# Composed convolution weights and a fused FFN on eight cores: other output tiles for the third composing steps, taps sent from two queues, a third weight piece behind them, and idle products in another place

## The chip, the cores and the metric

The kernel runs on all 8 cores of one Trainium2 chip. Each core takes 16 of the 128 samples and runs the same program; no core waits for another. The metric is the device time of the slowest core, in microseconds (us). TensorE (PE) has two clock levels here, 1.2 and 2.4 GHz; a matrix product in 32-bit floats leaves two records in the trace.

## The reference

Two blocks follow one another. Each computes `x = x + ffn(cond(x, cond_512))` on x of shape (128, 32, 512).

```python
def _layer(x, style, w, b, mw, mb, typ):
    s = style @ mw.T + mb
    weight = SCALE * w * s[:, None, :, None]
    demod = lax.rsqrt(jnp.sum(weight * weight, axis=(2, 3)) + EPS)
    weight = weight * demod[:, :, None, None]
    # 'same': conv 3; 'upsample': transposed conv stride 2, then blur;
    # 'same': conv 3; 'downsample': blur, then conv stride 2
```

`cond` runs four such layers (TYPES = same, upsample, same, downsample), all linear in x for a given style. The first block's FFN is silu(gate) * up with 1376 hidden units over the 512 positions, the second's a per-head up, exact gelu and down for 16 heads on permuted positions.

## The kernel before, in words

Because the four layers are linear, the kernel composes their weights into one convolution per sample, with 12 taps that span 12 positions. It then convolves once (`convolve`, L946), and computes the outermost positions apart in a small network (`net_products`, `net_values`).

The opening. A style product (L378) gives the modulation of all layers. `first_sums` (L397) sums the squares that one layer's demodulation needs, a chain over ACT and DVE makes the first factor from it, and DVE writes the seed of block 0 (L616). Meanwhile PE computes the second lifts (L423, L432), which ACT copies out of PSUM (`keep_lifts`, L442), and all demodulation sums (`style_sums`, L388). Between these stand idle products (`keep_warm`, L1137, 128 moving columns of zeros); `WARM_UPS` says how many stand at each place.

Composing. Per block (L = 0, 1) and half of the samples (hh = 0, 1) there are three steps, numbered n = 0 to 5 in `STEPS`. In each, `step` and `step_end` on PE multiply the last result by a lifted weight matrix, and `keep` on DVE scales the product into SBUF (L710; the third step writes the taps, L708). The third step makes 9 output tiles of 32 rows out of 7 input tiles (h2a, 4 tiles, and h2b, 4 tiles, one of them in both): three products of 128 output rows (L658 to L660), two of them summed into one bank, and one product of 32 rows (L681).

Then the taps. `shift_taps` (L726) copies them with six DMAs per half to five other windows and row groups, 960 KB per half; the first convolution of a half waits for all six. SyncE (SP) issues them, behind the loads of three weight pieces (`load_piece`, 768 KB each). SP, ACT and POOL each run their own list in order; so do PE and DVE. The lists are written out by hand in `build`, so each engine's order is the order of the calls in its block.

The later part. PE convolves block 0, adds the edges (L955), computes the last third step of block 1 (n = 5), then the 11 gate and up pieces and the down products (L1025 to L1027), and then block 1 in the same manner.

Of the kernel before, what the change touches and what calls it, by code (L numbers as in the profile page):

```python
# [18 lines left out]
F32 = mybir.dt.float32  # L19
# [3 lines left out]
ACT = mybir.ActivationFunctionType  # L23
# [3 lines left out]
P = 128  # L27
J = 4
# [75 lines left out]
LIFT3B = LIFT3A + 5 * CH  # L104
LIFT_COLS = LIFT3B + 8 * CH

# [14 lines left out]
class Sems:  # L121


    def __init__(self, ctx, nc, L):
# [15 lines left out]
        self.kept = sem("kept")  # L140
        self.taps_in = [sem(f"taps_in{hh}") for hh in range(2)]
# [51 lines left out]
def build(nc, d, out):  # L193
# [4 lines left out]
    with ExitStack() as top:  # L198
# [15 lines left out]
        zero_made = top.enter_context(nc.semaphore("zero_made"))  # L214
# [47 lines left out]
        zero_raw = sb("zero_raw", [P, 512])  # L262
# [27 lines left out]
        with ExitStack() as early:  # L290
# [13 lines left out]
            lift2w = [sb(f"lift2w_{L}", [P, TL, CH], F32, early) for L in range(BLOCKS)]  # L304
            second_seed = sb("second_seed", [P, TOK], F32, early)
# [11 lines left out]
        lift3b = [t[:, LIFT3B:LIFT_COLS] for t in lifts]  # L317
# [174 lines left out]
        def style_root(act, b, first):  # L492
            act.wait_ge(eps_ready, 1)
            act.wait_ge(prods, 2 if first else 3)
            src, dst = (b[:, 0:TB], first_dj[:]) if first else (by_layer(b), dj[:])
# [138 lines left out]
        def step(pe, L, n):  # L634
# [17 lines left out]
            if st == 2:  # L652
# [19 lines left out]
        def step_end(pe, L, n):  # L672
# [7 lines left out]
            else:  # L680
                last = MM(b[own, 0:HN], lift3a[L][:, P:P + CH], h2a[:, half], start=True, stop=True)  # L681
            last.then_inc(sems[L].lifted, 1)

        def keep(dve, L, n):
# [14 lines left out]
            if st == 1:  # L699
                dve.wait_ge(layer_factors, L + 1)  # L700
            if st == 2:
# [4 lines left out]
            for dst, src, at, r in tiles:  # L706
                if st == 2:
                    last = V.tensor_tensor(dst[:, half], src[r, at:at + HN], last_scale[L][r, half], ALU.mult)  # L708
                else:
# [3 lines left out]
            last.then_inc(X.kept, 1)  # L713

# [915 lines left out]
```

## Time and profile before

| | us |
|---|---|
| median of 3 runs (175.53 to 177.0) | 175.6 |
| the profiled execution's own time | 174.66 |
| its span on the slowest core, core 0 | 172.8 |
| spans of all cores | 169.7 to 172.8 |
| busy on core 0: PE / DVE / ACT / POOL | 166.2 / 76.2 / 54.6 / 72.4 |

The span runs from the first to the last instruction of one core. The profiled execution took 174.66 us, 1.86 us more than its longest span; the spans are what the rows below add up to. PE is busy for 96% of the span, and it carries 93% of the chain that ended last. A busy PE isn't yet a PE at its peak: a record's length also holds the pipeline's depth, so the distance of two starts is the better measure of what a product costs.

### The profile page before, as it was taken

How to read it: one execution, taken by the hardware profiler on the slowest of the kernel's cores; microseconds unless marked ns; L12 is line 12 of the kernel's file. 1: busy time of each engine (PE TensorE's matmuls, PEld its weight loads, DVE VectorE, ACT ScalarE, POOL GpSimd, SP SyncE). 2: the span in 40 equal slices, each digit the busy share in tenths (PEclk: the TensorE clock that was granted, in tenths of full speed). 3: DMA queues.
4: the chain of work that ended last, by engine and by line, in shares of the span. 5: the costliest groups of instructions: out<-in, count | busy, mean ns of one | idle time of the engine just before them, and what ended most of it. 6: DMA issues, size and time to landing. Idle time of an engine off the chain costs nothing.

```text
span 172.8 us, 2505 instructions; the slowest of 8 cores (169.7 to 172.8 us)
## 1 busy us (share of the span) xinstructions
PE 166.2 (96%) x940; PEld 136.1 (79%) x940; DVE 76.2 (44%) x187; ACT 54.6 (32%) x101; POOL 72.4 (42%) x81
## 2 busy tenths in 40 slices
PE   7999999999999999999999999999999999999980
PEld 7988777989788888888888888888888899967410
DVE  7826379256504430404040943404354474583540
ACT  4116369305115314327131323010600000617640
POOL 5935840029924385381625627960020000260063
PEclk9999999999999999999999999999999999999997
DMA  2898968934599975315050000000026416462023
GB/s 81 154 259 211 295 222 229 253 125 137 152 231 312 241 251 185 113 69 186 0 182 0 0 0 0 4 0 0 0 92 179 120 44 168 131 165 82 0 98 145
DMA packets 15243, 22.10 MB, mean 128 GB/s; under 512 B 1952, under 2 KB 10656, under 8 KB 14976
## 3 DMA queue, kind: packets, MB, share of 16 engines
q1 hardware_dynamic: 10912, 13.07, 27.0%
q10 hardware_dynamic: 3680, 6.78, 12.9%
q0 software_dynamic: 640, 2.10, 3.7%
q8 instruction: 7, 0.11, 0.3%
q14 instruction: 4, 0.03, 0.1%
HBM read 14.87 MB, written 3.15 MB: 104 GB/s over the span
## 4 chain that ended last, share of the span: by engine, by line
PE 93%; DVE 1%; ACT 1%; POOL 1%; issue 1%; POOLq 1%
PE bank L1027 16%; PE bank L1026 16%; PE bank L1025 16%; PE bank L946 11%; PE bank L1275 5%; PE bank L752 4%; PE bank L1137 3%; PE bank L1290 2%; PE bank L649 2%; PE bank L650 2%; PE bank L423 2%; PE bank L644 1%; ACT z_hi L967 1%; PE bank L1306 1%; POOL out_y L1129 1%; PE bank L658 1%
## 5 line engine op out<-in xcount | busy, mean ns | idle before, releaser
L1021 POOL TENSOR_TENSOR u_lo<-raw,u_hi 128x1024 fp32r<-128x1024 f32 (+1 forms) x11 | 25.8, 2346 | 44.1 <-ACT d_hi L1015 30.0
L1025 PE MATMUL bank<-z_hi,u_hi 128*128 128x512 f32 x80 | 31.1, 389 | 0.0
L1026 PE MATMUL bank<-z_lo,u_hi 128*128 128x512 f32 x80 | 31.1, 389 | 0.0
L1027 PE MATMUL bank<-z_hi,u_lo 128*128 128x512 f32 x80 | 31.1, 389 | 0.0
L1442 DVE TENSOR_TENSOR hid<-hid,bank 128x512 f32<-128x512 f32 (+1 forms) x11 | 7.6, 687 | 47.3 <-PE bank L1027 47.3
L946 PE MATMUL bank<-taps,xin 128*126 128x128 f32 (+1 forms) x192 | 23.4, 275 | 0.0
L946 PEld LDWEIGHTS bank<-taps,xin 128*126 128x126 f32 (+1 forms) x192 | 22.4, 190 | 0.7 <-issue 0.4
L1359 ACT ACTIVATE hid<-bank 128x512 f32<-128x512 f32 (+1 forms) x11 | 6.6, 598 | 38.1 <-PE bank L1027 33.5
L1026 PEld LDWEIGHTS bank<-z_lo,u_hi 128*128 128x128 f32 x80 | 15.0, 188 | 3.1
L1025 PEld LDWEIGHTS bank<-z_hi,u_hi 128*128 128x128 f32 x80 | 15.0, 188 | 3.1
L1027 PEld LDWEIGHTS bank<-z_hi,u_lo 128*128 128x128 f32 x80 | 15.0, 188 | 3.1
L1025 PE MATMUL bank<-d_hi,hid_hi 128*128 128x512 f32 (+1 forms) x44 | 17.1, 390 | 0.0
L1026 PE MATMUL bank<-d_lo,hid_hi 128*128 128x512 f32 (+1 forms) x44 | 17.1, 390 | 0.0
L1027 PE MATMUL bank<-d_hi,hid_lo 128*128 128x512 f32 (+1 forms) x44 | 17.1, 389 | 0.0
L1015 ACT ACTIVATE u_hi<-raw 128x1024 fp32r<-128x1024 f32 (+2 forms) x12 | 11.5, 967 | 16.7 <-PE bank L1027 8.3
L1021 POOL TENSOR_TENSOR d_lo<-raw,d_hi 128x512 fp32r<-128x512 f32 (+1 forms) x11 | 14.3, 1302 | 0.0
L1124 POOL DMA_INDIRECT picked<-x_columns,pcol_i x4 | 4.0, 1008 | 23.7 <-DMA x_columns<-columns 22.8
L912 ACT ACTIVATE rows<-bank 6x512 fp32r<-6x512 f32 x4 | 2.4, 588 | 29.7 <-PE bank L773 29.6
L1380 ACT ACTIVATE hid<-bank 128x512 f32<-128x512 f32 x16 | 8.3, 602 | 6.6 <-PE bank L1290 6.6
L1026 PEld LDWEIGHTS bank<-d_lo,hid_hi 128*128 128x128 f32 (+1 forms) x44 | 8.3, 188 | 1.7
L1025 PEld LDWEIGHTS bank<-d_hi,hid_hi 128*128 128x128 f32 (+1 forms) x44 | 8.3, 188 | 1.7
L1027 PEld LDWEIGHTS bank<-d_hi,hid_lo 128*128 128x128 f32 (+1 forms) x44 | 8.3, 188 | 1.7
(178 smaller groups left out, 248.9 us busy)
## 6 DMA issues: line engine op xcount, KB each, us to landing
raw<-in_gu ACTq DMA_DIRECT2D x7, 512.0 KB, 4.0
raw<-in_dn ACTq DMA_DIRECT2D x7, 256.0 KB, 4.5
raw<-in_gu SPq DMA_DIRECT2D x3, 512.0 KB, 7.5
taps<-taps SPq DMA_DIRECT2D x8, 192.0 KB, 3.5
taps<-taps SPq DMA_DIRECT2D x4, 288.0 KB, 3.5
xin<-in_xc SPq DMA_DIRECT2D x1, 1024.0 KB, 9.6
res<-in_xr SPq DMA_DIRECT2D x1, 1024.0 KB, 6.8
x_rows<-res SPq DMA_DIRECT2D x4, 256.0 KB, 2.3
```

The source lines that it names most:

```text
L752: last = MM(dst.rearrange("p g s n -> p (g s) n"), bd[:, l * KT + k, :], src.rearrange("p g s n -> p (g s) n"), start=(n == 0), stop=(n == ...
L946: last = MM(dst[0:n], xin[:, b, 1 + s:1 + s + n], taps[:, J * (1 - s):J * (2 - s), CH * b:CH * (b + 1)], start=(bb == 0 and s == 1), stop= ...
L1015: last = nc.scalar.activation(high, src, ACT.Copy)
L1021: last = G.tensor_tensor(low, src, high.bitcast(F32), ALU.subtract)
L1025: MM(dst, a_hi, b_hi, start=first, stop=False)
L1026: MM(dst, a_hi, b_lo, start=False, stop=False)
L1027: return MM(dst, a_lo, b_hi, start=False, stop=final)
L1137: MM(bank[1][:, 0:P], idle[:], idle[:], start=True, stop=True)
L1275: last = MM(perm_banks[part][:, own], gather[:, j, P * q:P * (q + 1)], (z_hi, z_lo)[part][:, j, own], start=(hh == 0 and j == 0), stop=(hh ...
L1359: nc.scalar.activation(hid[0:m, c % 2, :], pair(c)[0][0:m, :], ACT.Silu).then_inc(S.act_done, 1)
L1380: nc.scalar.activation(hid1[:, h, :], head_banks[h % len(head_banks)][:, :], ACT.Gelu).then_inc(N.act_done, 1)
L1442: V.tensor_tensor(gate[0:m], gate[0:m], up_rows[0:m, :], ALU.mult).then_inc(S.mul_done, 1)
```

## The change

Four edits, all in the part before and around the first convolution.

- First sums: `first_sums` takes all 128 columns of the squares (the others are zeros there), and the chain behind it reads columns 32 to 47. The four idle products that follow stand right behind it; the two single ones around `style_sums` are gone. The two halves' first steps stand next to each other, with the last second lifts behind both.
- Third steps: the 9 output tiles are cut as 4 from h2b alone, 4 from h2a alone, and 1 from three input tiles that lie in a new tile `h2c`. ACT copies h2c (`middle_taps`, 4 copies of 64 rows x 256 per block). One tile gets a part from either side, so DVE writes it twice: `keep` has four operations instead of three in these steps.
- Taps: of the six DMAs of block 0, SP issues three and ACT the other three. The third weight piece is loaded behind them, and ACT splits it (`piece_high`) after the first edge rows instead of before.
- Zeros: ACT fills `rows` from `idle` instead of from `zero_raw`, which POOL no longer makes.

```diff
         def first_sums(pe, b):

             own = slice(2 * CH, 3 * CH)
+            pe.wait_ge(squares_cleared, 1)
             pe.wait_ge(first_added, 2)
             pe.wait_ge(squared, 1)
-            MM(b[:, 0:TB], first_wsq[own].rearrange("p r o -> p (r o)"), sq[own, 0, 2, :], start=True, stop=True
-               ).then_inc(prods, 1)
+            MM(b[:, 0:ALL * TB], first_wsq[own].rearrange("p r o -> p (r o)"),
+               sq[own].rearrange("p q l n -> p (q l n)"), start=True, stop=True).then_inc(prods, 1)
...
 # step, st == 2
-                MM(a[:, 0:HN], lift3b[L][:, 0:P], h2b[:, half], start=True, stop=True)
-                MM(a[:, HN:2 * HN], lift3a[L][:, 0:P], h2a[:, half], start=True, stop=False)
-                MM(a[:, HN:2 * HN], lift3b[L][:, P:2 * P], h2b[:, half], start=False, stop=True)
+                MM(a[:, 0:HN], lift3b[L], h2b[:, half], start=True, stop=True)
+                MM(a[:, HN:2 * HN], lift3a[L], h2a[:, half], start=True, stop=True)
 # step_end
-                last = MM(b[own, 0:HN], lift3a[L][:, P:P + CH], h2a[:, half], start=True, stop=True)
+                pe.wait_ge(sems[L].middle, 2 * (hh + 1))
+                last = MM(b[own, 0:HN], lift3c[L], h2c[:, half], start=True, stop=True)
 # keep, st == 2
-                     2: ((h3[:, 0, :], a, 0, full), (h3[:, 1, :], a, HN, full), (h3[0:CH, 2, :], b, 0, own))}[st]
+                     2: ((h3[:, 1, :], a, HN, full), (h3[:, 0, :], a, 0, full), (h3[0:CH, 2, :], a, HN, slice(0, CH)),
+                         (h3[0:CH, 1, :], b, 0, own))}[st]
...
+        def middle_taps(act, L, hh):
+            half = slice(hh * HN, (hh + 1) * HN)
+            act.wait_ge(sems[L].kept, 3 + hh)
+            for own, src in ((slice(0, P // 2), h2b), (slice(P // 2, P), h2a)):
+                nc.scalar.activation(h2c[own, half], src[own, half], ACT.Copy).then_inc(sems[L].middle, 1)
...
 # SP
-                for c in range(RAWS):
+                for c in range(RAWS - 1):
                     load_piece(sp, c)
                 for hh in range(2):
-                    shift_taps(sp, 0, hh)
+                    shift_taps(sp, 0, hh, SHIFTS[0::2])
+                load_piece(sp, RAWS - 1)
                 sp.dma_start(res[:], d["xr"]).then_inc(S.res_in, 16)
...
 # PE
                 first_sums(pe, bank[6])
+                keep_warm(WARM_UPS[2])
                 second_lifts(pe, 0)
                 second_lifts(pe, 1)
-                keep_warm(WARM_UPS[2])
                 style_sums(pe, bank[5])
-                keep_warm(WARM_UPS[3])
-                step(pe, 0, 0)
-                step_end(pe, 0, 0)
+                for do in step, step_end:
+                    for hh in range(2):
+                        do(pe, 0, hh)
                 last_second_lifts(pe)
-                step(pe, 0, 1)
-                step_end(pe, 0, 1)
...
 # ACT
                 widen(act, 0)
+                middle_taps(act, 0, 0)
+                middle_taps(act, 0, 1)
                 group_factors(act)
...
-                for c in range(UBUFS):
+                shift_taps(act, 0, 0, SHIFTS[1::2])
+                piece_high(act, 0)
+                shift_taps(act, 0, 1, SHIFTS[1::2])
+                middle_taps(act, 1, 0)
+                middle_taps(act, 1, 1)
+                for c in range(1, UBUFS - 1):
                     piece_high(act, c)
                 rows_by_act(act, 0)
+                piece_high(act, UBUFS - 1)
                 z_high_parts(act, 0)
...
-WARM_UPS = (6, 3, 1, 1)
+WARM_UPS = (6, 3, 4)
```

PE, from the first sums to the second steps, before (bank0 and bank2 hold the two halves; the shape is output rows x moving columns):

```order
L1137 MATMUL bank1<-idle 128x128 x3
L397 MATMUL bank6<-sq,first_wsq 128x16 [waits squared,first_added]
L423 MATMUL bank3<-early_in,spread 128x64 [waits spread_ready,first_in]
...
L1137 MATMUL bank1<-idle 128x128
L388 MATMUL bank5<-sq,wsq 128x64 [waits squares_added,squared,squares_cleared]
...
L1137 MATMUL bank1<-idle 128x128
L644 MATMUL bank0<-h,lifts_0 128x256 [waits seed_0]
L678 MATMUL bank0<-h,lifts_0 128x256
...
L432 MATMUL bank7<-early_in,last_spread 32x64 x4
L644 MATMUL bank2<-h,lifts_0 128x256 [waits seed_0]
L678 MATMUL bank2<-h,lifts_0 128x256
```

and in the changed kernel:

```order
L1157 MATMUL bank1<-idle 128x128 x3
L401 MATMUL bank6<-sq,first_wsq 128x128 [waits squared,first_added,squares_cleared]
L1157 MATMUL bank1<-idle 128x128 x4
L427 MATMUL bank3<-early_in,spread 128x64 [waits spread_ready,first_in]
...
L391 MATMUL bank5<-sq,wsq 128x64 [waits squares_added,squared,squares_cleared]
...
L648 MATMUL bank0<-h,lifts_0 128x256 [waits seed_0]
L648 MATMUL bank2<-h,lifts_0 128x256 [waits seed_0]
L681 MATMUL bank0<-h,lifts_0 128x256
L681 MATMUL bank2<-h,lifts_0 128x256
...
L436 MATMUL bank7<-early_in,last_spread 32x64 x4
L653 MATMUL bank0<-h,lift2a_0 128x256 [waits lift2_0,kept_0]
```

The first sums went from 16 to 128 columns, four idle products moved up behind them, and the last second lifts now stand right ahead of the second step that reads them.

PE, from the third step of block 1's first half to the first convolution, before:

```order
L650 MATMUL bank5<-second_seed,lift2w_1 128x256
L658 MATMUL bank0<-h,lifts_1 128x256 [waits kept_0,kept_1]
L659 MATMUL bank0<-h,lifts_1 128x256
L660 MATMUL bank0<-h,lifts_1 128x256
L681 MATMUL bank1<-h,lifts_1 32x256
L946 MATMUL bank4<-taps,xin 128x128 [waits sides_cleared,x_in0_0,taps_in0_0]
```

and in the changed kernel:

```order
L654 MATMUL bank5<-second_seed,lift2w_1 128x256
L662 MATMUL bank0<-h,lifts_1 128x256 [waits kept_0,kept_1]
L663 MATMUL bank0<-h,lifts_1 128x256
L685 MATMUL bank1<-h2c,lifts_1 32x256 [waits middle_1]
L966 MATMUL bank4<-taps,xin 128x128 [waits sides_cleared,x_in0_0,taps_in0_0]
```

One product is gone, and the 32-row product waits for ACT's copy (`middle_1`) instead of for nothing.

ACT, from the group tables to the first two weight pieces, in the changed kernel (h2c is the new tile):

```order
L733 ACTIVATE h2c<-h 64x256 [waits kept_0]
L733 ACTIVATE h2c<-h 64x256
...
L588 ACTIVATE tg<-tab 32x64 [waits second_factors,tables,seed_factor_1,layer_factors]
...
L1362 ACTIVATE rows<-idle 128x512 [waits idle_ready]
...
L1366 ACT_TABLE_LOAD
...
L746 DMA taps<-taps 64x3x256 [waits kept_0,taps_cleared,taps_zeroed]
...
L1035 ACTIVATE u_hi<-raw 128x1024 [waits piece_in0_0]
...
L746 DMA taps<-taps 64x3x256 [waits kept_0,taps_cleared,taps_zeroed]
...
L733 ACTIVATE h2c<-h 64x256 [waits kept_1]
...
L733 ACTIVATE h2c<-h 64x256 [waits kept_1]
...
L1035 ACTIVATE u_hi<-raw 128x1024 [waits piece_in1_0]
```

Before, this stretch held only the tables, the fill of `rows`, the table load and the three pieces; the two groups of taps' DMAs and the eight copies are new there.

## Rows read from the trace of the kernel before

**Rows 1.** Cores: span and mean granted TensorE clock.

```profile
core 0: 172.8 us, clock 0.993
core 1: 172.0 us, clock 0.992
```

**Rows 2.** Timeline of core 0, PE, opening: start, length, engine, line, operation, count.

```profile
4.49 1.65 PE L1137 MATMUL bank<-idle 128*128 128x128 f32 x6
6.07 0.60 PE L397 MATMUL bank<-sq,first_wsq 32*128 32x16 f32 x2
6.60 2.82 PE L423 MATMUL bank<-early_in,spread 96*128 96x64 f32 x12
...
11.03 1.06 PE L644 MATMUL bank<-h,lifts 128*128 128x256 f32 x2
...
14.75 0.59 PE L649 MATMUL bank<-h,lift2a 128*128 128x256 f32 x2
```

**Rows 3.** The same of core 1.

```profile
4.48 1.34 PE L1137 MATMUL bank<-idle 128*128 128x128 f32 x6
...
9.00 0.70 PE L644 MATMUL bank<-h,lifts 128*128 128x256 f32 x2
...
10.06 0.75 PE L432 MATMUL bank<-early_in,last_spread 96*32 96x64 f32 x10
...
11.71 0.59 PE L649 MATMUL bank<-h,lift2a 128*128 128x256 f32 x2
```

**Rows 4.** Timeline of core 1, PE, ahead of the first convolution.

```profile
26.03 0.59 PE L659 MATMUL bank<-h,lifts 128*128 128x256 f32 x2
26.46 0.59 PE L660 MATMUL bank<-h,lifts 128*128 128x256 f32 x2
26.99 0.62 PE L681 MATMUL bank<-h,lifts 128*32 128x256 f32 x2
29.63 0.60 PE L946 MATMUL bank<-taps,xin 128*128 128x128 f32 x3 [2.02 <-DMA taps<-taps]
```

**Rows 5.** Timeline of core 0, PE, the first convolution.

```profile
30.59 2.92 PE L946 MATMUL bank<-taps,xin 128*128 128x128 f32 x24
```

**Rows 6.** Timeline of core 1, ACT.

```profile
10.84 0.30 ACT L442 ACTIVATE lift2w<-bank 32x160 f32<-32x160 f32 x1 [1.39 <-PE bank L432]
...
15.37 1.33 ACT L584 ACTIVATE tg<-tab 32x64 f32<-32x64 f32 x4
20.22 2.19 ACT L1342 ACTIVATE rows<-zero_raw 128x512 fp32r<-128x512 f32 x4 [3.52 <-POOL zero_raw L1102]
...
24.04 1.04 ACT L1015 ACTIVATE u_hi<-raw 128x1024 fp32r<-128x1024 f32 x1
```

**Rows 7.** Timeline of core 1, DVE: third step, block 1's first, its second.

```profile
18.73 1.07 DVE L708 TENSOR_TENSOR taps<-bank,last_scale 128x256 f32<-128x256 f32 x3 [1.15 <-PE bank L681]
20.35 0.42 DVE L710 TENSOR_TENSOR h<-bank,tab 128x256 f32<-128x256 f32 x1 [0.54 <-PE bank L678]
...
24.70 0.75 DVE L710 TENSOR_TENSOR h<-bank,tab 128x256 f32<-128x256 f32 x2
```

**Rows 8.** Timeline of core 1, POOL: the diagonal of block 1.

```profile
17.78 1.04 POOL L546 TENSOR_TENSOR diag<-early_in,last_parts 64x512 fp32r<-64x512 f32 x1
```

**Rows 9.** Timeline of core 0, ACT, later: an activation and a DMA issue (ACTq).

```profile
44.87 0.60 ACT L967 ACTIVATE z_hi<-bank 128x512 fp32r<-128x512 f32 x1 [1.78 <-PE bank L955]
44.87 0.33 ACTq L991 DMA_DIRECT2D raw<-in_gu  x1
```

**Rows 10.** DMA issues of core 1 about 14 us: destination, size, us to landing.

```profile
raw<-in_dn SPq DMA_DIRECT2D x1, 256.0 KB, 12.0
```

**Rows 11.** DMA issues of core 1 about 24 us.

```profile
taps<-taps SPq DMA_DIRECT2D x1, 64.0 KB, 6.0
```

**Rows 12.** Tile taps, core 1: DMA issues, ns min/median/max, first and last start.

```profile
L726 SPq DMA_DIRECT2D taps<-taps x24: 605/624/1008, 19.9 to 50.8; - x24
```

**Rows 13.** Windows of core 1: length, PE busy (records), PEclk, DMA share, GB/s.

```profile
24.20:29.60 5.40, 3.41 (x15) 1.00 1.04 233
```

More of the change, by code:

```diff
@@ L304, in build @@
             lift2w = [sb(f"lift2w_{L}", [P, TL, CH], F32, early) for L in range(BLOCKS)]
+            h2c = sb("h2c", [P, TOK], F32, early)
             second_seed = sb("second_seed", [P, TOK], F32, early)
@@ L316, in build @@
         lift3a = [t[:, LIFT3A:LIFT3B] for t in lifts]
-        lift3b = [t[:, LIFT3B:LIFT_COLS] for t in lifts]
+        lift3b = [t[:, LIFT3B:LIFT3C] for t in lifts]
+        lift3c = [t[:, LIFT3C:LIFT_COLS] for t in lifts]
         h = sb("h", [P, 4, TOK])
@@ L494, in style_root @@
             act.wait_ge(prods, 2 if first else 3)
[L495 removed]
+            src, dst = (b[:, 2 * TB:3 * TB], first_dj[:]) if first else (by_layer(b), dj[:])
             nc.scalar.activation(dst, src, ACT.Sqrt, bias=eps[:, 0:1]).then_inc(roots, 1)
@@ L704, in keep @@
             tiles = {0: ((h1a, a, 0, full), (h1b[L], a, HN, own)), 1: ((h2a, a, 0, full), (h2b, a, HN, full)),
-                     2: ((h3[:, 0, :], a, 0, full), (h3[:, 1, :], a, HN, full), (h3[0:CH, 2, :], b, 0, own))}[st]
+                     2: ((h3[:, 1, :], a, HN, full), (h3[:, 0, :], a, 0, full), (h3[0:CH, 2, :], a, HN, slice(0, CH)),
+                         (h3[0:CH, 1, :], b, 0, own))}[st]
             for dst, src, at, r in tiles:
+                if st == 2 and src is b:
+                    dve.wait_ge(X.outer, hh + 1)
                 if st == 2:
                     last = V.tensor_tensor(dst[:, half], src[r, at:at + HN], last_scale[L][r, half], ALU.mult)
+                    if at == HN and r == full:
+                        last.then_inc(X.outer, 1)
                 else:
@@ L1338, in _ @@
                 widen(act, 0)
+                middle_taps(act, 0, 0)
+                middle_taps(act, 0, 1)
                 group_factors(act)
-                act.wait_ge(zero_made, 1)
+                act.wait_ge(idle_ready, 1)
                 for g in range(SUBS):
-                    nc.scalar.activation(rows[:, g, :], zero_raw[:], ACT.Copy)
+                    nc.scalar.activation(rows[:, g, :].rearrange("p (a n) -> p a n", n=P),
+                                         idle[:].unsqueeze(1).to_broadcast([P, 512 // P, P]), ACT.Copy)
                 act.wait_ge(const_in, 16)
                 nc.scalar.activation(pick[:], pick_raw, ACT.Copy).then_inc(consts, 1)
-                nc.scalar.activation(warm[:, 1:2], zero_raw[0:PICK_ROWS, 0:1], ACT.Silu)
-                for c in range(UBUFS):
+                nc.scalar.activation(warm[:, 1:2], idle[0:PICK_ROWS, 0:1], ACT.Silu)
+                shift_taps(act, 0, 0, SHIFTS[1::2])
[4 more added lines that the diff above has]
+                for c in range(1, UBUFS - 1):
                     piece_high(act, c)
                 rows_by_act(act, 0)
+                piece_high(act, UBUFS - 1)
                 z_high_parts(act, 0)
@@ L1368, in _ @@
                         piece_high(act, n)
-                nc.scalar.activation(warm[:, 2:3], zero_raw[0:PICK_ROWS, 0:1], ACT.Gelu)
+                nc.scalar.activation(warm[:, 2:3], idle[0:PICK_ROWS, 0:1], ACT.Gelu)
                 act.wait_ge(N.up_in, 16)
@@ L1544, in shared_layouts @@
                     lift3[la, :, u, :] = weights[0, :, :, k1]
-        lift3b = lift3[3:, :, :8].copy()
-        lift3b[0, :, 4:] = 0
+        lift3c = np.zeros((J, CH, CH), f)
+        for at, la in enumerate((3, 4, 2)):
+            lift3c[at] = lift3[la, :, 4]
         first[0:KT * CH, W2 + L * CH:W2 + (L + 1) * CH] = weights[1].transpose(2, 1, 0).reshape(KT * CH, CH)
```

17 lines of the change are left out of this document (10 added, 7 removed).

## The prediction

> **What bounds the kernel now.** I read the cores first: core 0 spans 172.8 us and core 1 172.0, at nearly the same mean granted clock [rows 1]. PE is busy almost throughout, so I looked for the point from which all cores run alike. It is the first convolution: core 0 starts it at 30.59 and has 142.2 us left [rows 1, 5], core 1 starts at 29.63 and has 142.4 left [rows 1, 4]. So the time is the start of the first convolution plus about 142.2, and two things set that start.
>
> On core 0 it is TensorE's clock. PEclk reads 1.00 there, but the records' lengths tell the level. The six records of idle products behind the style products take 1.65 us on core 0 and 1.34 on core 1 [rows 2, 3]: core 1 rises from 1.2 to 2.4 GHz among them, core 0 does not. Core 0 then runs a 16-column sum and twelve 64-column records, 2.82 us long, and its first seed product takes 1.06 (256 columns twice at 1.2 GHz) against 0.70 on core 1. Its second step starts at 14.75, core 1's at 11.71, 3.04 us apart [rows 2, 3]. Its rise lies in between, past the seed products. Core 7's rows are those of core 0; the other six rise as early as core 1.
>
> On core 1 it is the taps. PE has finished everything ahead of the convolution at 27.61 and waits 2.02 us for the taps' DMAs [rows 4]. The last of them, 64 KB issued about 23.6, takes 6.0 us [rows 11]; the DMA engines are fully busy at 233 GB/s [rows 13], and the third piece's last 256 KB, issued at 14.0, took 12.0, so they landed at 26 among the taps [rows 10].
>
> The median of the runs is 0.94 us above the profiled execution's own 174.66, whose longest span is 172.8. I sum against the span and come back to the 0.94 at the end.
>
> **The change part by part**, on core 1's rows first, with the clock risen.
>
> *Idle products and sums.* Core 1's seed product starts at 9.00 [rows 3], when the seed is ready, not when PE is. The wide first sums add at most 0.1, and four idle products there instead of two further down add 0.45; both end before 9.00. Cost 0, covered by DVE's chain to the seed; without that cover, 0.5.
>
> *Order of the first steps.* Between the last second lifts (10.06, 0.75 long) and the second step (11.71) stand two products today, under which ACT copies the lifts out in 0.30 [rows 3, 6]. Now nothing stands between. The last lifts start 0.86 later (two products of 0.43, by the distance of L659 and L660 [rows 4]), at 10.92, and end at 11.67; with ACT's 0.30 and two handovers the second step starts at 12.05. Cost 0.34.
>
> *Third steps.* One product of 0.43 less in each of four. Two lie in block 0's third step, so block 1's seeds start at 0.34 - 0.86 = 0.52 earlier. One lies right before the convolution, one after it, behind block 0's last edges, where PE is the chain.
>
> *ACT's copies and POOL's wait.* The group tables (15.37 to 16.70) now stand behind the copies of h2c, the second pair of which can't start before block 0's second steps are kept, about 16.5. I take 0.75 for a pair (0.35 + 0.40, from four `tg` operations in 1.33 and the 0.30 of a 32x160 copy [rows 6]), which puts the tables' end at 19.1 instead of 16.70. POOL's diagonal, ready at 18.82 [rows 8], moves by as much, to 21.2, and PE waits for it some 0.8. That wait is hidden: DVE is the later one. DVE runs from 20.35 to 25.45 nearly without a pause, and 25.45 releases the third step of block 1 [rows 7]. DVE starts this run 0.52 earlier, does one operation more (0.35, a third of 1.07) and waits 0.15 for POOL's bias factors. Sum: 25.4 instead of 25.45, so 0.
>
> *To the convolution.* Behind 25.4 stand two products instead of three (-0.43) and the 32-row product, which waits for ACT's pair: 25.4 + 0.75 = 26.2, or 26.7 when ACT is still issuing taps. PE is there at 26.3. I take +0.2. PE would be ready at 27.61 - 0.05 - 0.43 + 0.2 = 27.3.
>
> *Taps.* The 768 KB of the third piece no longer land ahead of them: at 233 GB/s that is 3.3 us, 29.6 becomes 26.3. Six issues at 0.62 to 0.70 on one queue [rows 12] become three and three, which ends the issues 2 us earlier. So the taps are there before 27.3, and the wait of 2.02 goes. What is late next is PE itself. The third piece lands some 7 us behind 26, about 33; ACT splits it about 36.5 and POOL takes it later still.
>
> A rule weighs against the two queues: "issuing from several engines concurrently only saves the sequencer's issue time" (the Trainium skill, Trainium Kernel Development and Optimization, Key Constraints). The trace agrees as far as it goes: the engines' share is 1.04 while the taps move [rows 13]. By it alone the split moves no byte sooner.
>
> *The clock of cores like core 0.* Its records until 6.14 are the same as before. Right there it had 16 columns and then 64 [rows 2]; now come 128 columns and four idle products of 128. I take it that the dense run carries it to 2.4 GHz among these. Then it pays for a few records at 1.2 GHz, 0.4 behind core 1, and at worst 0.9 if the rise comes at the last idle product. I take 0.6: convolution at 27.9 instead of 30.59. The Trainium skill (TensorE: Matmul & The Clock Gate, What's actually happening) has it that activity releases the throttle; no row here yet shows that the new activity is enough.
>
> *After the convolution.* -0.43, and +0.1 because DVE's fourth operation brings the edge rows 0.35 later, of which about 0.25 was slack. 142.2 becomes 141.9.
>
> Sum: 27.9 + 141.9 = 169.8, 3.0 under 172.8. Own time 174.66 - 3.0 = 171.7. Of the 0.94 between profile and median I keep half, since a later rise of the clock on some core is my likeliest cause of it: **172.2 us**.
>
> **Rivals.**
>
> 1. *The clock isn't rescued.* For: cold idle products before 6.1 did not lift core 0 either. Against: the low-column stretch that follows them is the one visible difference. A core at 1.2 GHz then also pays for the added idle products, 0.53 each (1.65 for three [rows 2]). Its seed product starts at 12.3 instead of 11.03, its second step about 15.5, and the shorter third steps only make that up: convolution at 30.6, 172.5, own time 174.4, median 175.0. Chance 0.22.
>
> 2. *ACT issues late.* Its DMAs stand behind `rows`, `pick` and a table load, 20.22 to 24.04 [rows 6], which now start 1.1 earlier and end about 23.0. For my forecast, a DMA was issued at the moment the activation before it started, 44.87 [rows 9]; that shows one instruction ahead, not seven. If ACT issues only at 23.0, the last of three goes at 24.5 and lands 3.9 to 4 us later, convolution about 28.8, clock 0.6: 29.4 + 141.9 = 171.3, median 173.7. The Trainium skill (Advanced Engine Details and Errata, Engine Queue Depths) gives ScalarE eight places, by which the issues would go at 19.7. Chance 0.18.
>
> 3. *The DMA engines are simply full.* Other traffic takes the freed place, the taps land at 29.6 whatever stands in the queue: 171.5, median 173.9. Against: the total before that moment is 0.77 MB less. Chance 0.05.
>
> 4. *Slower: ACT becomes the bound.* On a core whose clock stays low everything is 2.7 later: ACT free at 26.5, three issues, a piece, three issues, then the h2c pair that PE's 32-row product waits for. With issues at the 1.008 us of the longest [rows 12], the pair ends about 33, convolution 33.4, time 178. It takes both the low clock and no issue ahead, and pays from about 32.5 on. Chance 0.06.
>
> The forecast itself has 0.49, its own range 171.2 to 173.3.
>
> **Numbers.** A measurement of this kernel tells 1% (1.75 us) from no change. Faster by more, under 173.85: nearly all of the forecast, half of rivals 2 and 3, a tenth of rival 1: 0.63. Within 1%: 0.31. Slower: 0.06. The range 171.0 to 175.1 leaves out rival 4, the upper part of rival 1 and a little below.
>
> **What would show it.** Right: all eight cores have 128-column records of 0.11 by 7.5 us, seed products by 9.9, no wait for taps before the convolution, its start at 27.3 to 28.2, 141.9 left. Wrong: a core whose seed products last 1.06 (rival 1); a wait for taps with ACTq issues later than 22 (rival 2) or at 20 (rival 3); PE idle before L685 for ACT's h2c by more than 0.5 (rival 4). A remainder other than 141.9 means that I misread the later part.

## The result and the profile after

The changed kernel takes 179.18 us (median of 4 runs, 178.22 to 179.6) against 176.3 of the kernel before in the same measurement; the ratio is 1.022, 95% interval 1.017 to 1.027. Forecast were 172.2 us and a gain, so the prediction was wrong, in sign too. Below, medians are over all runs of a kernel, while a ratio leaves out runs more than 1.5% above the kernel's fastest, which here a single core can cause; three kernels have no ratio for that reason.

The spans by core and their mean granted clock, profiled execution of the changed kernel:

```profile
core 0: 177.5 us, clock 1.000
core 1: 170.5 us, clock 0.997
core 2: 175.7 us, clock 0.995
core 3: 170.6 us, clock 0.992
...
core 7: 176.3 us, clock 0.994
```

Five cores span 170.5 to 171.2, three span 175.7 to 177.5. Before, all lay between 169.7 and 172.8, core 0 at the top [rows 1]. In each of the other three runs one or two cores are that long, not always the same ones, and the rest stay at 170.5 to 171.5. One long core is enough, since the time is the slowest core's. The mean clock doesn't tell them apart: the longest core has 1.000.

The PE timeline does. Core 0, opening (start, length, engine, line, operation, count, then what ended a wait in front of it); L1157 are the idle products, L401 the first sums, L427 the second lifts, L391 the style sums, L648 and L681 the first step, L436 the last lifts, L653 and L654 the second step:

```profile
4.49 1.65 PE L1157 MATMUL bank<-idle 128*128 128x128 f32 x6
6.07 0.79 PE L401 MATMUL bank<-sq,first_wsq 32*128 32x128 f32 x2
6.79 2.08 PE L1157 MATMUL bank<-idle 128*128 128x128 f32 x8
8.66 2.66 PE L427 MATMUL bank<-early_in,spread 96*128 96x64 f32 x12
11.11 1.06 PE L391 MATMUL bank<-sq,wsq 128*128 128x64 f32 x4
11.97 2.02 PE L648 MATMUL bank<-h,lifts 128*128 128x256 f32 x4
...
17.38 1.19 PE L653 MATMUL bank<-h,lift2a 128*128 128x256 f32 x2 [0.48 <-ACT lift2w L446]
...
20.07 1.00 PE L654 MATMUL bank<-h,lift2w 128*128 128x256 f32 x2
20.91 0.60 PE L653 MATMUL bank<-h,lift2a 128*128 128x256 f32 x2
...
35.30 0.62 PE L685 MATMUL bank<-h2c,lifts 128*32 128x256 f32 x2 [1.28 <-ACT h2c L733]
35.85 1.37 PE L966 MATMUL bank<-taps,xin 128*128 128x128 f32 x10
```

And core 1:

```profile
4.49 1.41 PE L1157 MATMUL bank<-idle 128*128 128x128 f32 x6
5.83 0.48 PE L401 MATMUL bank<-sq,first_wsq 32*128 32x128 f32 x2
6.25 1.16 PE L1157 MATMUL bank<-idle 128*128 128x128 f32 x8
7.24 1.45 PE L427 MATMUL bank<-early_in,spread 96*128 96x64 f32 x12
8.53 0.61 PE L391 MATMUL bank<-sq,wsq 128*128 128x64 f32 x4
8.97 1.10 PE L648 MATMUL bank<-h,lifts 128*128 128x256 f32 x4
...
12.10 0.67 PE L653 MATMUL bank<-h,lift2a 128*128 128x256 f32 x2 [0.48 <-ACT lift2w L446]
...
21.54 0.47 PE L455 MATMUL bank<-diag,ones 128*128 128x512 f32 x1 [0.71 <-POOL diag L550]
...
25.96 0.59 PE L662 MATMUL bank<-h,lifts 128*128 128x256 f32 x2
26.39 0.59 PE L663 MATMUL bank<-h,lifts 128*128 128x256 f32 x2
28.37 0.62 PE L685 MATMUL bank<-h2c,lifts 128*32 128x256 f32 x2 [1.38 <-ACT h2c L733]
28.92 2.92 PE L966 MATMUL bank<-taps,xin 128*128 128x128 f32 x24
```

A pair of 256-column records is 0.59 long at 2.4 GHz and 1.06 at 1.2. Core 1 is up among the first idle products; core 0 still runs the second step's last 1.2 GHz records at 20.07. Before, core 0 was up when its second step began at 14.75 [rows 2]. Cores 2 and 7 of this execution have core 0's rows until 17.37 and rise there. I call cores that are first up well behind the first idle products late, and the others early. The convolution starts at 35.85 on core 0 and 28.92 on core 1, against 30.59 and 29.63 before [rows 4, 5]. What is left from there is 141.6 on both (177.5 - 35.85, 170.5 - 28.92). So a late core loses its time ahead of the convolution: against core 1, core 0 is 5.28 behind at the second step (17.38 against 12.10), and 7.0 when block 0's third step starts, by then at 2.4 GHz.

Core 1 starts its convolution 0.7 earlier than before, but it isn't typical. Before, the six early cores started it at 27.90 to 29.63, mean 28.92, behind waits for taps of 0.45 to 2.02; core 1 had the longest. Now the five early cores start it at 28.91 to 29.10, mean 29.00. Ahead of the convolution the early cores as a group gain nothing.

Core 1's ACT ahead of the convolution (ACTq are its DMA issues):

```profile
14.89 0.85 ACT L733 ACTIVATE h2c<-h 64x256 f32<-64x256 f32 x2
...
17.95 1.32 ACT L588 ACTIVATE tg<-tab 32x64 f32<-32x64 f32 x4
19.30 1.15 ACT L1362 ACTIVATE rows<-idle 128x512 fp32r<-128x512 f32 x2
19.87 0.68 ACTq L746 DMA_DIRECT2D taps<-taps  x1
20.36 0.61 ACT L1362 ACTIVATE rows<-idle 128x512 fp32r<-128x512 f32 x1
20.58 0.67 ACTq L746 DMA_DIRECT2D taps<-taps  x1
...
24.31 2.77 ACTq L746 DMA_DIRECT2D taps<-taps  x3
27.46 1.73 ACT L733 ACTIVATE h2c<-h 64x256 f32<-64x256 f32 x4 [2.77 <-issue]
```

The taps' wait of 2.02 [rows 4] is gone. In its place stands 1.38 for `h2c`, whose copies wait for nothing but ACT's three issues of 2.77.

The last third step of block 1, on core 1, before and in the changed kernel (L1160 and L1180 are the first gate products behind it):

```profile
43.70 0.59 PE L658 MATMUL bank<-h,lifts 128*128 128x256 f32 x2
45.64 0.50 PE L1160 MATMUL bank<-z_hi,u_hi 128*128 128x512 f32 x1
```

```profile
43.33 0.59 PE L662 MATMUL bank<-h,lifts 128*128 128x256 f32 x2
44.84 0.50 PE L1180 MATMUL bank<-z_hi,u_hi 128*128 128x512 f32 x1
```

The step itself takes 1.51 instead of 1.94, which is the product less. But counted from the convolution's start it begins at 14.41 instead of 14.07, so 0.1 is left of the gain. All eight cores of either execution show the same within 0.02. What is left from the convolution's start to the end is 141.7 to 142.3 on the eight cores before and 141.6 to 142.2 now (means 142.0 and 141.8).

### The profile page after: what moved, and what is told of

Same layout as the page of the kernel before. It is cut to its first block, busy times and chain, and to the rows that moved or that the text cites. A ratio compares the mean times of both kernels' runs of the same rounds, so it can differ in the third digit from the quotient of the medians.

```text
span 177.5 us, 2511 instructions; the slowest of 8 cores (170.5 to 177.5 us)
## 1 busy us (share of the span) xinstructions
PE 168.7 (95%) x936; PEld 137.6 (78%) x936; DVE 77.4 (44%) x191; ACT 57.9 (33%) x109; POOL 71.9 (40%) x80
## 4 chain that ended last, share of the span: by engine, by line
PE 86%; ACT 6%; ACTq 2%; DVE 1%; issue 1%; POOLq 1%; POOL 1%
PE bank L1046 16%; PE bank L1045 16%; PE bank L1047 16%; PE bank L966 11%; PE bank L1293 5%; PE bank L1157 4%; PE bank L772 3%; PE bank L1308 2%; ACTq L746 2%; PE bank L653 2%; PE bank L654 1%; PE bank L427 1%; ACT z_hi L987 1%; ACT rows L1362 1%; PE bank L648 1%
## 5 line engine op out<-in xcount | busy, mean ns | idle before, releaser
L1041 POOL TENSOR_TENSOR d_lo<-raw,d_hi 128x512 fp32r<-128x512 f32 (+1 forms) x11 | 14.3, 1302 | 0.0
```

The lines of the kernel that those rows point to most:

```text
L1041: last = G.tensor_tensor(low, src, high.bitcast(F32), ALU.subtract)
```

## The experiments

Two questions: which part of the change makes the late cores later, and what the other parts are worth. All timed runs have the kernel before beside them on the same chip; its median there was 174.9 to 176.8.

**Which half of the change.** `a_old_opening` is the changed kernel with the opening of before: 16-column first sums, places `(6, 3, 1, 1)` for idle products, last lifts between the halves of the first step. `b_new_opening` is the kernel before with the new opening alone.

> The changed kernel with the opening of before: narrow first sums, idle products and first steps in their old places. Tiles, h2c and the two queues stay. Theory 'opening': the late rise of the clock comes from the opening alone; late cores rise about 13 us again, the slowest span is 171.5 to 174.5 and the time 173.5 to 176.5, at or below before. Rival 'tiles and queues': the third steps and ACT's longer list cost the time; it stays at 178 to 180.

> The kernel before with the new opening alone: wide first sums, four idle products behind them, both halves' first steps next to each other. Theory 'opening': late cores rise at 17 or later, the time is 178 to 181, 1 to 3% above before. Rival 'tiles and queues': no slower than before plus 0.5, 176 to 177.

Measured: `a_old_opening` takes 175.36 us, `b_new_opening` 179.09 us with a ratio of 1.023 (1.017 to 1.030), which is the changed kernel's own ratio. The kernel before, beside them, took 175.37. The ratio of `a_old_opening`, 0.988 (0.981 to 0.996), rests on the three fastest of its eleven runs, so I go by its median: no gain. The opening carries the whole loss, and the other half of the change brings nothing by itself. The long cores of `b_new_opening` span 174.9 to 177.3, most of those of `a_old_opening` 172.0 to 173.9. Not all of the latter are late: core 4 of its profiled run was up by 6, fell back to 1.2 GHz at its first step and spans 172.6.

**Which part of the opening.** Three kernels undo one part each.

```diff
 a_old_order
-                for do in step, step_end:
-                    for hh in range(2):
-                        do(pe, 0, hh)
+                step(pe, 0, 0)
+                step_end(pe, 0, 0)
                 last_second_lifts(pe)
+                step(pe, 0, 1)
+                step_end(pe, 0, 1)
 a_old_idle
-                keep_warm(WARM_UPS[2])
                 second_lifts(pe, 0)
                 second_lifts(pe, 1)
+                keep_warm(WARM_UPS[2])
                 style_sums(pe, bank[5])
+                keep_warm(WARM_UPS[3])
 ...
-WARM_UPS = (6, 3, 4)
+WARM_UPS = (6, 3, 1, 1)
```

`a_narrow_sums` has the first sums over `sq[own, 0, 2, :]` again, 16 columns.

> The changed kernel with one part of the opening undone: the last lifts stand between the two halves of the first step again (seed, end, last lifts, seed, end). Wide first sums and the four idle products stay. Both theories: the wait of 0.48 for lift2w goes, so cores that rise early span 170.0 to 170.3 in place of 170.5 to 171.3. Theory A (the order is what delays the rise: five 64-column lifts and the wait of 0.48 stand right behind the dense first step): late cores rise by 14 to 15, spans up to 174, time 175 to 176. Theory B (the place of the idle products is what does it: second lifts and style sums follow each other with nothing dense between): late cores still rise at 17 or 21, spans 175 to 177.5, time 177.5 to 179.

> The changed kernel with another part of the opening undone: the four idle products ahead of the second lifts go, and one stands behind the second lifts and one behind the style sums, as before. Wide first sums and the new order of the first steps stay. Early cores: two 128-column products fewer in the stretch, spans 170.4 to 171.2. Theory A (order): late cores still 175 to 177.5, time 177.5 to 179. Theory B (place of the idle products): late cores rise by 14 to 15, spans up to 174, time 175 to 176. A third theory (only the sum of small things counts, the rise then depends on where it stands) would put both this and the undone order between, 176 to 177.5.

> The changed kernel with the first sums 16 columns wide again in place of 128, all else kept. The theories of order and of idle products both expect no change: late cores 175.5 to 177.8, time 178.5 to 179.5. If instead the wide first sums matter for the rise (they are the denser form), more cores are late or later, time above 179.5.

Measured:

- `a_old_order`: 177.88 us, 1.011 (1.005 to 1.017), late cores at 175.3 to 176.2.
- `a_old_idle`: 176.3 us, 1.001 (0.994 to 1.008), late cores at 173.8 to 174.5. One core of the profiled run spans 177.1; it too was up at about 13.5, and it loses 3.4 more behind the convolution's start.
- `a_narrow_sums`: 178.45 us, with three runs at 177.8 to 179.4 and one of 173.12 in which no core was late.

Against the changed kernel's 179.18, measured on its own, the place of the idle products is the larger part (2.9), the order the smaller one (1.3), the width of the sums none that shows.

Two more fill the square of idle products ahead of the second lifts and behind them.

> The changed kernel with the four idle products ahead of the second lifts kept, and one more behind the second lifts and one behind the style sums, as the kernel before had them. Early cores: 170.5 to 171.8. Theory C (what delays the rise is that nothing dense stands between second lifts, style sums and seed any more): late cores rise by 14 to 15, spans up to 174.5, time 175.5 to 176.5. Theory D (what delays it is the four products ahead, which put the whole 64-column stretch 1.9 us later in a core that runs at 1.2 GHz): late cores rise at 17 or later as in the changed kernel, spans 175.5 to 178.5, time 178 to 180.

> The changed kernel without the four idle products ahead of the second lifts, and with none behind them: first sums, second lifts, style sums and first step follow each other. Theory C (nothing dense between): late cores still rise at 17 or later, spans 175 to 177, time 177 to 179. Theory D (four products ahead): late cores rise by 14, spans up to 174.3, time 175 to 176.3. Early cores 170.4 to 171.5 in both.

| idle products ahead of the lifts | behind | median | late cores' spans |
|---|---|---|---|
| 4 (the change) | none | 179.18 | 175.7 to 177.8 |
| 4 | 1 behind lifts, 1 behind sums | 178.72 | 175.3 to 177.1 |
| none | 1 and 1 | 176.30 | 173.8 to 174.5 |
| none | none | 176.18 | up to 174.6 |

Theory D's time holds: the four ahead cost 2.4 to 3.0, whatever stands behind. The single ones behind are worth nothing in the median, but they are on the cores that don't set it. In the profiled run of `a_no_idle` five of the six early cores fell back to 1.2 GHz in the first step and span 172.4 to 173.5; with the single ones, in `a_old_idle`, none fell. Core 0 of `a_no_idle`, up before 6.6:

```profile
8.13 0.63 PE L391 MATMUL bank<-sq,wsq 128*128 128x64 f32 x4
9.16 1.50 PE L648 MATMUL bank<-h,lifts 128*128 128x256 f32 x4 [0.40 <-DVE h L620]
10.45 1.91 PE L681 MATMUL bank<-h,lifts 128*128 128x256 f32 x4
```

PE never paused in core 0 of the changed kernel between 4.49 and the wait of 0.48 before 17.38, and it stayed at 1.2 GHz.

**Place or amount.** `a_idle_behind` is the changed kernel with `keep_warm(WARM_UPS[2])` moved from ahead of the two `second_lifts` to behind them, same four products.

> The changed kernel with its four idle products behind the second lifts in place of ahead of them: the same number of products, the same columns. Theory P (it is where the 64-column lifts stand that counts, the four ahead push them back by 1.9 us in a core at 1.2 GHz): late cores rise by 14, as without the four, spans up to 174.3, time 175.5 to 176.5. Theory Q (what counts is the time that the four add at 1.2 GHz, wherever they stand): late cores rise at 15 or later, spans 175 to 177.5, time 177.5 to 179.5. Early cores 170.5 to 171.5 in both.

The first run gave 173.35 us, 0.989 (0.982 to 0.996), with one late core of 32 (174.2), below what either theory expected. That looked like a cure. But `a_behind_best` (below), with the same stretch, had seven late cores of 32 on another chip, so I took it again beside the fastest version.

> The changed kernel with its four idle products behind the second lifts, a second time, beside the fastest version on one chip. In the first run one core of 32 rose late; in the kernels with 64-column lifts behind which four products stood and the old order of first steps, seven of 32 did, by 4 on early ones. If the place of the four products keeps cores from being late: no or one late core of 48 and 173.1 to 173.5. If it only lets late cores rise earlier, at about 14 in place of 17 to 21: late cores at 173.5 to 174.8, time 175.3 to 176.3 (and the first run's cores were early by luck or by their chip).

It gave 176.72 us, above the 175.3 to 176.3 that I expected and level with the 176.77 of the kernel before beside it, with nine late cores of 48, at 174.1 to 175.9. A late core of it, core 1:

```profile
6.79 2.82 PE L427 MATMUL bank<-early_in,spread 96*128 96x64 f32 x12
9.40 2.02 PE L1157 MATMUL bank<-idle 128*128 128x128 f32 x8
11.21 0.95 PE L391 MATMUL bank<-sq,wsq 128*128 128x64 f32 x4
11.96 1.92 PE L648 MATMUL bank<-h,lifts 128*128 128x256 f32 x4
13.72 1.03 PE L681 MATMUL bank<-h,lifts 128*128 128x256 f32 x4
```

Its first step starts at 11.96 as in the changed kernel, so the four products cost it the same time. But its first step's ends (L681) take 1.03 where a late core of the changed kernel takes 1.91: it rises by 13.7, not at 17 or 21. So place decides, not amount (theory P), and what place buys is an earlier late rise. Whether it also makes late cores fewer is open: 10 of 80 in the two measurements, against 7 of 32 in the changed kernel. The first run's quiet was luck or its chip.

**The lifts' columns.** `a_wide_lifts` gives the six second lifts 120 moving columns in place of 64, of which 64 are used:

```diff
-                last = MM(lift_products[:, a].rearrange("p l o -> p (l o)"),
-                          spread[own_rows, a].rearrange("p q o -> p (q o)"), w2, start=True, stop=True)
+                at = a * BLOCKS * CH
+                last = MM(bank[3][:, at:at + 120], spread[own_rows, a].rearrange("p q o -> p (q o)"),
+                          early_in[own_rows, W2:W2 + 120], start=True, stop=True)
```

`b_wide_lifts` does it to the kernel before.

> The changed kernel with 120 moving columns instead of 64 in each of the six second lifts (the further columns land where the next product overwrites them, or are not read). Theory 'opening', in this form: what keeps the late cores at 1.2 GHz is the stretch of products with few columns, so filling it makes them rise by 10 us; no span above 172.5, time 172 to 174. Rival: the rise does not depend on it, and late cores of 175.7 to 177.8 remain, time 178 to 180.

> The kernel before with one edit, the second lifts with 120 moving columns in place of 64. If the density of that stretch is what the late rise hangs on, in whichever opening: late cores rise at 9 to 11 in place of 13.3, their conv waits for the taps like the early ones', spans 169 to 172, time 173 to 174. If the effect needs the four idle products ahead of the lifts (they end the low stretch together), late cores stay as before: 172.5 to 174, time 175.0 to 175.8.

`a_wide_lifts`: 174.76 us, 0.996 (0.992 to 1.000), no span above 173.4. That is 4.4 below the changed kernel from this one edit, and still 0.8 above my range. Its late cores rise within the lifts. `b_wide_lifts`: 177.4 us, 0.998 (0.987 to 1.009), a miss against both figures. Two of its cores, 6 and 7, still rose at about 14, as in the kernel before: without the four products ahead, the wide lifts did not bring the rise forward. An early core of it, core 2, shows another cost of the kernel before:

```profile
27.16 0.62 PE L682 MATMUL bank<-h,lifts 128*32 128x256 f32 x2
31.72 4.56 PE L947 MATMUL bank<-taps,xin 128*128 128x128 f32 x24 [3.94 <-DMA taps<-taps]
```

PE waits 3.94 for the taps, and then the 24 records of the convolution take 4.56 in place of 2.92: TensorE has fallen back to 1.2 GHz. Here the windows' PEclk does show it, in the column behind POOL's busy time (windows of core 2):

```profile
30.00:40.00 10.00, 8.02 (x54) 7.83 (x55) 1.75 (x7) 0.00 (x0) 0.00 (x0) 0.83 0.62 164
```

No profile of a kernel with the change's queues and third piece shows a taps wait there on any core. On that point this half of the change does what the prediction gave it; the wait for `h2c` takes the gain back.

**The wait for `h2c`.** `a_h2c_first` puts `middle_taps(act, 1, 0)` ahead of `shift_taps(act, 0, 1, SHIFTS[1::2])` on ACT; `a_old_opening_h2c_first` does it on top of `a_old_opening`.

> The changed kernel with block 1's first h2c pair ahead of ACT's three DMA issues for the second half, instead of behind them. Theory: PE's wait of 1.3 for h2c ahead of the convolution goes on every core, since the pair then ends about 26.5 and not 28.3; cores with an early clock span 169.2 to 170.2 instead of 170.5 to 171.5, the slowest core gains the same 1.0 to 1.4. Rival: the taps aren't there either by then; the wait moves to them and the gain is under 0.4.

> The changed kernel with the whole opening of the kernel before, and the middle taps of the second half's first copy ahead of ScalarE's second group of tap transfers: what is left of the change is the third steps, the queues and the third piece, without the wait of 1.3 for h2c. If the two effects add: early cores 168.6 to 169.0 (170.0 less 1.3), against 169.0 to 169.3 of the kernel before's undisturbed cores; late cores 172.0 to 172.5; time 173.8 to 174.3. If another wait takes the place of the one for h2c (the taps, now 1.3 earlier wanted), early cores stay at 169.5 to 170, time 174.8 to 175.4.

`a_h2c_first` takes 177.14 us, 1.010 (1.003 to 1.017), and `a_old_opening_h2c_first` 175.91 us, 0.998 (0.989 to 1.007). The shortest cores fall to 169.0 and 168.5, from 170.5 and 169.8. On top of the old opening the edit does not lower the median, which was 175.36 without it and which I had expected at 173.8 to 175.4. The cores that set it were late, or met the further wait shown below. In core 0 of `a_h2c_first`, PE doesn't wait and the copies go ahead of the issues (first row PE, the others ACT):

```profile
26.95 0.62 PE L685 MATMUL bank<-h2c,lifts 128*32 128x256 f32 x2
```

```profile
25.64 0.42 ACT L733 ACTIVATE h2c<-h 64x256 f32<-64x256 f32 x1 [0.96 <-DVE h L723]
25.73 0.65 ACTq L746 DMA_DIRECT2D taps<-taps  x1
26.08 0.41 ACT L733 ACTIVATE h2c<-h 64x256 f32<-64x256 f32 x1
26.75 1.30 ACTq L746 DMA_DIRECT2D taps<-taps  x2
```

With the old opening three cores meet another wait further on, of 1.60, 2.04 and 2.17, the last on core 5:

```profile
37.31 4.53 PE L965 MATMUL bank<-taps,xin 128*128 128x128 f32 x24 [2.17 <-issue]
```

It is the convolution of the third group, whose taps are the ones issued later now. The profile names no releaser, so that these taps are what it waits for is my reading. The clock falls behind the two longer waits as well (4.53 and 4.54 against 2.82 on core 0), not behind that of 1.60. `a_h2c_first` has this wait on no core. The other kernels with the copies first show it on two to four cores, 0.3 to 1.8 long and without that fall; kernels with the copies behind the issues never do.

**Putting it together.** `a_best` is the changed kernel with wide second lifts, the old order of first steps and `h2c`'s copies first. `a_best_no_idle` leaves its four idle products out; `a_behind_best` has them behind 64-column lifts, `a_behind_best_wide` behind wide ones.

> The changed kernel with three edits: second lifts with 120 moving columns, the last lifts between the two halves of the first step, and the middle taps of the second half's first copy ahead of ScalarE's second group of tap transfers. If the three effects add: early cores 170.5 - 1.3 (ScalarE's issues behind the copy) - 0.4 (wait for lift2w) = 168.8 to 169.5; cores that rise late rise within the second lifts as with the wide lifts alone (2.2 to 2.5 more), 171.0 to 171.7; time 172.8 to 173.5, below both kernels. If the order pushed the rise (theory A), there are also fewer late cores. If the wide lifts' effect needs the new order, late cores reach 173 to 175 and the time is 175 to 177.

> The fastest version so far (wide second lifts, last lifts between the halves, h2c's second copy pair ahead of the issues) without the four idle products ahead of the second lifts. If wide lifts alone bring the rise: late cores rise by 9 to 11, spans 168.5 to 171, time 172.0 to 173.1. If the four products ahead are needed to carry the dense stretch up to the rise, as the one core at 1.2 GHz until 13.9 in the kernel before with wide lifts suggests: some cores rise at 13 to 14, spans up to 172.5, time 173.3 to 174.5.

> The changed kernel with three edits: the four idle products behind the second lifts (which stay 64 columns wide), the last lifts between the two halves of the first step, and h2c's second copy pair ahead of ScalarE's second group of tap transfers. If the place of the four products keeps the clock up in every core, as in the run with that edit alone, and the other two effects add (0.4 to 0.5 and 1.3 to 1.4 on each core): every core 168.5 to 169.8, time 170.8 to 171.8, the fastest of all. If the earlier convolution then waits for taps or input in some core (0.6 to 2.2 in the runs with h2c's copies ahead): 171.8 to 173.5. If the place only shifted the odds of a late rise: some cores at 171.5 to 173, time 173.5 to 175.

> As the kernel before it in this call, with the second lifts at 120 moving columns too. If the place of the four products already settles the rise, the wide lifts add nothing (0 to 0.1 on PE, which runs 0.48 for twelve 64-column and 120-column passes alike at these counts): 170.8 to 171.8. If some cores are still late behind 64-column lifts, the wide ones are faster by 0.5 or more.

> The fastest version (wide second lifts behind the four idle products, last lifts between the halves, h2c's second copy pair ahead of the issues) a second time, for its interval: late cores rise within the second lifts, 170.5 to 171.6 against 168.5 to 169.7 of early ones, time 172.8 to 173.6. If its first result hung on its chip, spans of 172 to 173.5 appear and the time is 174 to 175.

`a_best`: 173.10 us, 0.984 (0.978 to 0.990), and again on another chip 173.47, 0.988 (0.983 to 0.994). It beats both kernels. In the two profiled runs the early cores span 168.5 to 169.8, and no core of any run is above 171.9. Late core 3 of the second measurement:

```profile
6.79 2.08 PE L1158 MATMUL bank<-idle 128*128 128x128 f32 x8
8.66 2.17 PE L428 MATMUL bank<-early_in,spread 96*128 96x120 f32 x12
10.66 0.56 PE L391 MATMUL bank<-sq,wsq 128*128 128x64 f32 x4
```

The style sums' four records take 0.56 there (1.06 in the changed kernel): it is up by 10.7, before the first step. Without the four idle products the same kernel takes 174.36 (1.000, 0.995 to 1.005), and a late core rises only at about 13.9. Behind the lifts they give 175.09 (64 columns; the kernel before took 174.86 there) and 174.05 (120 columns; 0.995, 0.991 to 0.998). My expectation of 170.8 to 171.8 for those two rested on the quiet first run of `a_idle_behind` and fell with it; one run of `a_behind_best`, without a late core, reached 171.71. So the four products ahead help, but only with the wide lifts behind them, and the wide lifts need them too. (The 0.48 for twelve passes in one expectation is wrong; at 2.4 GHz the twelve records take 1.55 at 64 columns and 1.6 at 120.)

## Why the prediction was wrong

**The step that failed is the clock of cores like core 0**: "I take it that the dense run carries it to 2.4 GHz among these", 0.6 behind core 1. Core 0 started its convolution 6.93 behind core 1. The new 128-column work on core 0 ended at 8.87 with the clock down. The reason that I had for the step did not come out of the rows either. I called the stretch of few columns the one visible difference, but core 1 ran the same stretch in the same kernel, and it was up before the stretch began [rows 3]. And core 0 had just run three idle products of 128 columns without rising [rows 2].

**Rival 1 had the right side and the wrong size.** It placed the seed at 12.3 and the second step at 15.5 and let the rise stay where it was, which gave 30.6 and 175.0. The seed came at 11.97, but the second step at 17.38 and the convolution at 35.85. The rise did not stay where it was: it came at 17.4 to 20.9 instead of about 13.4, some 4 to 7 later, with the work moved. What I left out was the rival that the idle products themselves postpone the rise. It would have ended slower, and the square of idle products shows it. The slower rival that I had (ACT as the bound, 178) named almost the measured time and was not the reason: PE waits 1.28 for ACT on the late core, as on the early ones.

**The wait for `h2c`, taken as 0.2, is 1.2 to 1.4** on every core. I had seen that the pair might stand behind ACT's issues, but let that end it at 26.7; the three issues alone take 2.77 on ACT (24.31), where the issues on SP took 0.624 each [rows 12], and the pair starts at 27.46. Putting the copies first gave back 1.4 on early cores (170.5 to 169.1).

**POOL's diagonal** makes PE wait 0.71 (0.8 forecast), but the wait isn't hidden. PE runs from 21.54 to the third step without a pause, so PE and not DVE is the chain, and that step starts at 25.96 where I had 25.4. This 0.5 and the 1.2 of `h2c` are why an early core starts its convolution at 28.92, not 27.3.

**Behind the convolution** two terms of the sum can be told apart. The third step is 0.43 shorter, as forecast. The edge rows bring it 0.34 later, where the prediction had 0.1 and called the rest slack, so 0.1 is left and not 0.33. That 141.6 lies near the forecast 141.9 says little: the two cores that the prediction took its 142.2 and 142.4 from were among the longest of eight (141.7 to 142.3).

**Right were:** the order of first steps, second step at 12.10 for a forecast of 12.05, though on a late core it also stands in the way of the rise (1.3 of the median); the wide sums and idle products hidden on an early core, seed at 8.97; the taps' wait gone; ACT issuing ahead of its activations, the first issue at 19.87, near 19.7 and not at rival 2's 23.0. The Trainium skill (Advanced Engine Details and Errata, Engine Queue Depths) gives ScalarE eight places; the first group's issues at 19.87 and 20.58 beside activations still running agree.

The sum for an early core alone would have been 28.92 + 141.6 = 170.5 and, with the 1.86 between span and run, 172.4: near the forecast by its number, but by luck, since for such a core the working had 27.3 and missed by 1.6. Runs without a late core, 173.12 and 173.11 in `a_narrow_sums` and `a_idle_behind`, have their slowest core at 171.3.

On the rule that I weighed: the Trainium skill (TensorE: Matmul & The Clock Gate, What's actually happening) says that activity releases the throttle. Core 0 was active without a pause from 4.49 to 16.9, over 12 us, and rose only at 20.9, behind a wait of 0.48; cores 2 and 7 rose right behind that wait. The rise follows work on every core, as the rule has it, but these rows show that unbroken work isn't enough to say when.

**Open:** why the same four products ahead of 64-column lifts delay the rise and behind them don't, and what makes a core late in one run and not in the next; no core, no die and no edit fixed that, and the share of late cores differed between measurements of one kernel (1 of 32, 9 of 48). Why early cores fell back in `a_no_idle` is open as well. What `a_old_opening_h2c_first` waits for in the third group wasn't tested.

## What to carry to other kernels

When the slowest of several cores sets the time and its clock rises late, look at every core's first records and treat the rise as something that the order of work moves: price an edit there by what each piece costs at 1.2 GHz and let the rise move both ways. Filler ahead of sparse work can make it later. Here the cure was to widen the sparse work behind the filler (4.4 us); widening it without the filler did not bring the rise forward. Before you price a wait, read it on every core: the one of 2.02 that the forecast started from was the longest of six. When DMA issues are shared out to a compute engine, count them by their length on that engine (here 2.77 for three) and put whatever another engine waits for ahead of them.

## What the runs showed of the hardware

Late cores rose at about 13.5 to 14 with 64-column lifts right behind the first sums, at 17 or 21 with four 128-column products between (about 14.3 and 16.7 with the two single ones behind as well, 16.5 to 17 with the old order), at about 10.7 with the four and wide lifts, and at about 14 with wide lifts alone. In `a_no_idle` core 3 rose by 6, fell back at its first step (2.07 for four records) and rose again at about 12.8; four more cores did alike, behind waits of 0.20 to 0.50, while core 5 waited 0.39 and stayed up. The same kind of wait (0.40, on cores of `a_best_no_idle`) behind wide lifts was not followed by a fall, and core 4 of `a_old_opening` fell at its first step with no wait that the profile shows. A granted clock of 1.00 in the profile didn't mean 2.4 GHz in the opening (core 0 has a mean of 1.000 and 16 us at 1.2); record lengths told it. Falls from 2.4 GHz do show in it: 0.57 from 9 to 13 us on core 2 of `a_no_idle`. PE waits of 2.04 to 3.94 before the convolution or in it were followed by a fall to 1.2 GHz on four cores, 1.6 to 1.7 more for 24 records; waits of 1.60, 1.76 and 2.02 on other cores were not. Three taps issues on ACT took 2.77 in one place and one of them 1.79 in another, against 0.68 for the first.
